# The verdict read between two feed-forwards, the last attention steps in another order, and an exit by channel halves

### What does this kernel compute?

```python
x = x + 0.5 * ffn(layernorm(x))       # w_gate, w_up (1376 x 512), w_down (512 x 1376), ternary
h = layernorm(x)
x = x + h + attention(h)              # for each of 512 positions l: 8 x 8 scores over 256 channels
x = x + 0.5 * ffn(layernorm(x))

ffn(x):  gate, up = (x / 128) @ w_gate.T, (x / 128) @ w_up.T
         q = trunc(clip(silu(gate) * up * 128, -128, 127)); return trunc(clip(q @ w_down.T * 128, -128, 127))
attention(q): prob = softmax(q q^T / sqrt(c)) over the batch; return prob q
```

### What does the change do?

All engines read the verdict in another place: ScalarE and VectorE before the second feed-forward, GpSimd before its part of it, SyncE before the stores of the last block, and TensorE at its end. VectorE makes the verdict's row maximum before the attention loop, and GpSimd turns it into the verdict at the end of its grouping steps. In the last attention steps VectorE masks the last scores ahead of the softmax of the step before, and the statistics of two steps come after the last softmax; TensorE makes the messages of step NK-2 one channel half before and one after turning the last probabilities; ScalarE loads the Silu table after the copy of the last turned probabilities and not before it. At the exit, tiles go in the order 0, 2, 1, 3: messages, statistics, aggregates and the reciprocal root are made for one channel half and then for the other, with the addition of eps on VectorE. The first gate tile's high part is made in two halves of 256 columns, and the up tile's high part goes before both low parts. The first block of the second feed-forward stands outside the loop on every engine. The clock-keeping matmuls at the exit are 7 and not 10.

```diff
+    BY_HALF = [c + CC * n for c in range(CC) for n in range(ST // CC)]
+    IN_ORDER = list(range(ST))
...
-            if f == 0:
-                body(f, 0, True, False)
-            with eng.Fori(1 if f == 0 else 0, NB - 1) as j:
+            body(f, 0, f == 0, False)
+            with eng.Fori(1, NB - 1) as j:
                 body(f, j, False, False)
...
+        def read_verdict(m, eng):
+
+            if m.ternary:
+                eng.wait_ge(m.s.verdict, 1)
+                return eng.value_load(verdict[0:1, 0:1], min_val=0, max_val=P * H)
...
-            with sp.Fori(0, NB) as j:
+            with sp.Fori(0, NB - 1) as j:
                 store(j)
+            other = read_verdict(m, sp)
+            store(NB - 1)
             sp.wait_ge(s.stored, 16 * NT)
+            return other
...
+            def gate_high_of_half(blk, c):
+
+                pe.wait_ge(s.x_hi, ST * blk + ST // CC * (c + 1))
+                halves = [t.rearrange("p (n c k) -> p c n k", c=CC, k=P)[:, c] for t in
+                          [bank[GATE_BANK][:, 0, :]] + [m.xt[0][:, k, :] for k in range(KC)]]
+                for k in range(KC):
+                    last = nc.tensor.matmul(halves[0], m.w[0][:, k, 0:P], halves[1 + k],
+                                            start=(c == 0 and k == 0),
+                                            stop=(not m.ternary and c == CC - 1 and k == KC - 1))
+                return last
+
+            def first_gate_up_after_attention():
+
+                unit = NB * IT
+
+                def sweep(which, part, start, stop):
+                    w = m.w_half[which] if part else m.w[which]
+                    for k in range(KC):
+                        last = nc.tensor.matmul(bank[UP_BANK if which else GATE_BANK][:, 0, :], w[:, k, 0:P],
+                                                m.xt[part][:, k, :], start=(start and k == 0),
+                                                stop=(stop and k == KC - 1))
+                    return last
+                pe.wait_ge(s.silu_done, unit)
+                gate_high_of_half(NB, 0)
+                gate = gate_high_of_half(NB, 1)
+                pe.wait_ge(s.inter_done, unit)
+                up = sweep(1, 0, True, not m.ternary)
+                if m.ternary:
+                    pe.wait_ge(s.x_lo, ST * (NB + 1))
+                    gate = sweep(0, 1, False, True)
+                gate.then_inc(s.gate_ready, 1)
+                if m.ternary:
+                    up = sweep(1, 1, False, True)
+                up.then_inc(s.up_ready, 1)
...
             steps_of_attention(pe, attend)
+            turn_values(NK - 1, 1)
             turn_probs(NK - 2, 0)
-            turn_values(NK - 1, 1)
+            messages(NK - 2, 0, [0])
             turn_probs(NK - 1, 1)
-            messages(NK - 2, 0)
+            messages(NK - 2, 0, [1])
             messages(NK - 1, 1)
-            keep_clock(10)
-            turn_x(NB)
+            keep_clock(7)
+            turn_x(NB, BY_HALF)
+            first_gate_up_after_attention()
             blocks(pe, 1, ffn_block)
+            return read_verdict(m, pe)
...
             keep_values(NK - 1, 1)
+            keep_probs(NK - 1, 1)
             load_table(ACT.Silu)
-            keep_probs(NK - 1, 1)
-            for st in range(ST):
-                keep_x(NB, st)
+            for n, st in enumerate(BY_HALF):
+                keep_x(NB, st, n)
+            other = read_verdict(m, act)
             blocks(act, 1, ffn_block)
+            return other
...
+                if isinstance(k, int) and k == NK - 3:
+                    mask_scores(k + 2, b)
+                    softmax(k + 1, 1 - b)
+                    add_messages(k, slice(0, B))
+                    return
...
             def norm_after_attention():
 
                 first = ST // CC
-                add_messages(NK - 1, slice(0, first))
-                step_stats(NK - 1)
-                for st in range(ST):
-                    dve.wait_ge(s.step_stats, ST * (NK - 1) + st + 1)
-                    nc.vector.bn_aggr(ln_mv[:, st, :], step_st[:, st, :]).then_inc(s.ln_aggr, 1)
-                for st in range(ST):
-                    ln_apply(NB, st, slice(st, st + 1))
+                for c in range(CC):
+                    tiles = BY_HALF[first * c:first * (c + 1)]
+                    add_message(NK - 1, c, slice(0, first))
+                    dve.wait_ge(s.msg_added, CC * (NK - 1) + c + 1)
+                    for st in tiles:
+                        step_stats_of(NK - 1, st)
+                    for n, st in enumerate(tiles):
+                        dve.wait_ge(s.step_stats, ST * (NK - 1) + first * c + n + 1)
+                        nc.vector.bn_aggr(ln_mv[:, st, :], step_st[:, st, :]).then_inc(s.ln_aggr, 1)
+                    ln_add_eps(slice(c, ST, CC), ST * NB + first * (c + 1), 1 + c)
+                for n, st in enumerate(BY_HALF):
+                    ln_apply(NB, st, slice(st, st + 1), n, 1 if n < first else len(PARTS))
                 if m.ternary:
-                    for st in range(ST):
-                        keep_x_rest(NB, st)
+                    for n, st in enumerate(BY_HALF):
+                        keep_x_rest(NB, st, n)
                 add_messages(NK - 1, slice(first, B))
...
             mask_scores(1, 1)
+            if m.ternary:
+
+                nc.vector.tensor_reduce(worst[:, 0:1], viol[:, :], AX.X, ALU.max).then_inc(s.worst_row, 1)
             steps_of_attention(dve, attend)
+            softmax(NK - 1, 1)
+            step_stats(NK - 4)
             step_stats(NK - 3)
-            softmax(NK - 1, 1)
             add_messages(NK - 2, slice(0, B))
             step_stats(NK - 2)
             norm_after_attention()
-            if m.ternary:
-
-                nc.vector.tensor_reduce(worst[:, 0:1], viol[:, :], AX.X, ALU.max).then_inc(s.worst_row, 1)
             dve.wait_ge(s.msg_added, CC * (NK + 1))
+            other = read_verdict(m, dve)
             blocks(dve, 1, ffn_block)
-            if m.ternary:
-                dve.wait_ge(s.worst_all, 1)
-                nc.vector.tensor_copy(verdict[:, :], worst[:, 1:2]).then_inc(s.verdict, 1)
+            return other
...
-            rstd_ln(NB)
             if m.ternary:
                 pool.wait_ge(s.worst_row, 1)
                 nc.gpsimd.partition_all_reduce(worst[:, 1:2], worst[:, 0:1], P, RMAX).then_inc(s.worst_all, 1)
+                pool.wait_ge(s.worst_all, 1)
+                nc.gpsimd.tensor_copy(verdict[:, :], worst[:, 1:2]).then_inc(s.verdict, 1)
+            for c in range(CC):
+                pool.wait_ge(s.ln_eps, len(PARTS) * NB + (len(PARTS) if c else 1))
+                nc.gpsimd.tensor_tensor(ln_rs[:, c::CC], ln_ve[:, c::CC], minus_half[:, c::CC],
+                                        ALU.pow).then_inc(s.ln_rstd, c + 1)
+            other = read_verdict(m, pool)
             with pool.Fori(1, NB) as j:
                 rstd_ln(NB + j)
+            return other
...
 
-            program(ternary, eng)
-            eng.wait_ge(ternary.s.verdict, 1)
-            other = eng.value_load(verdict[0:1, 0:1], min_val=0, max_val=P * H)
+            other = program(ternary, eng)
             with eng.If(other > 0):
                 program(general, eng)
```

More of the change, by code:

```diff
@@ L370, in turn_weights, with turn_x @@
                     turn_weight(slot)
-            def turn_x(blk):
-                for st in range(ST):
-                    n = ST * blk + st
-                    pe.wait_ge(s.ln_done, n + 1)
+            def turn_x(blk, sts=IN_ORDER):
+                for n, st in enumerate(sts):
+                    pe.wait_ge(s.ln_done, ST * blk + n + 1)
                     if st < 2:
@@ L454, in ffn_block @@
                 blk = NB * f + j
-                for i in range(IT):
+                done = 1 if f and isinstance(j, int) and j == 0 else 0
+                for i in range(done, IT):
                     if first and m.ternary:
@@ L496, in turn_probs, with messages @@
                 last.then_inc(s.turned_prob, 1)
-            def messages(k, b):
+            def messages(k, b, channels=range(CC)):
                 pe.wait_ge(s.value_copied, CC * (k + 1))
                 pe.wait_ge(s.prob_copied, k + 1)
-                for c in range(CC):
+                for c in channels:
                     at_least(pe, s.msg_added, CC * (k - 1) + c + 1)
@@ L561, in keep_weights, with keep_x @@
                     keep_weight(slot)
-            def keep_x(blk, st):
-                act.wait_ge(s.turned_x, ST * blk + st + 1)
+            def keep_x(blk, st, n=None):
+                act.wait_ge(s.turned_x, ST * blk + (st if n is None else n) + 1)
                 nc.scalar.activation(m.xt[0][:, :, P * st:P * st + P], quarters(TURN_BANKS[st]),
@@ L719, in ln_aggregate, with ln_add_eps, ln_apply @@
                 nc.vector.bn_aggr(ln_mv[:, st, :], ln_st[:, st, :]).then_inc(s.ln_aggr, 1)
-            def ln_apply(blk, st, tile):
-                n = ST * blk + st
```

(27 more changed lines are left out.)

### What did one profiled run look like?

The page is one execution under the profiler, slowest core; times in us unless marked ns, Lnnn a source line. Parts: engine busy times, 40 slices in busy tenths (PEclk is TensorE's granted clock), DMA queues, the critical chain, the costliest instruction groups (busy, mean ns, idle before and its releaser), DMA issues.

```text
span 494.6 us, 7783 instructions
## 1 busy us (share of the span) xinstructions
PE 471.5 (95%) x2413; PEld 295.7 (60%) x2421; DVE 310.1 (63%) x628; ACT 349.1 (71%) x640; POOL 91.9 (19%) x153
## 2 busy tenths in 40 slices
PE   6999999999999999996998899999999999999992
PEld 3666646665666556643998656656665566556650
DVE  6456658777878766679688754556545655553433
ACT  3888777888788878773667356686667666767673
POOL 4431801442143303064220211000100010000000
PEclk9999999999999999998999999999999999999998
DMA  8992421221122200000000000001000200020002
GB/s 284 356 315 72 137 93 44 66 84 38 28 79 66 55 1 0 1 1 1 1 0 2 0 2 0 1 16 69 0 0 0 85 0 0 0 87 1 1 0 89
DMA packets 22320, 25.68 MB, mean 52 GB/s; under 512 B 2448, under 2 KB 12688, under 8 KB 22288
## 3 DMA queue, kind: packets, MB, share of 16 engines
q1 hardware_dynamic: 22288, 25.30, 16.4%
HBM read 21.10 MB, written 4.19 MB: 51 GB/s over the span
## 4 chain that ended last, share of the span: by engine, by line
PE 89%; DVE 4%; ACT 3%; issue 1%; DMA 1%; POOL 1%; SPq 0%; ACTq 0%; DVEq 0%; POOLq 0%
PE bank L419 64%; PE bank L434 14%; PE bank L478 3%; PE bank L505 2%; PE bank L387 2%; PE bank L365 1%; DMA stage<-in_L_ffn_w_up_dram 1%; PE bank L487 1%; DVE doubled L767 1%; ACT stage L659 1%; DVE x_res L797 1%; PE bank L495 1%; POOL ln_rs L1010 0%; DVE h_st L731 0%; SPq L297 0%
## 5 line engine op out<-in xcount | busy, mean ns | idle before, releaser
L776 DVE SCALAR_TENSOR_TENSOR inter<-bank,up_scale,inter 128x512 f32<-128x512 f32 (+1 forms) x88 | 66.0, 750 | 100.5 <-PE bank L419 100.1
L767 DVE SCALAR_TENSOR_TENSOR doubled<-signs,inter 128x512 int16<-128x512 int8 (+1 forms) x120 | 85.1, 709 | 54.2 <-ACT signs L610 28.6
L419 PE MATMUL bank<-t_xhi,t_wup 128*128 128x512 f32 (+1 forms) x352 | 112.0, 439 | 0.0
L419 PE MATMUL bank<-t_xhi,t_wgate 128*128 128x512 f32 (+1 forms) x352 | 98.8, 402 | 0.8 <-ACT t_xhi L566 0.8
L583 ACT ACTIVATE signs<-inter 128x512 int8<-128x512 f32 (+1 forms) x88 | 55.3, 629 | 53.0 <-DVE inter L776 52.3
L419 PE MATMUL bank<-t_xlo,t_hgate 128*128 128x512 f16 (+1 forms) x352 | 91.3, 382 | 0.0
L419 PE MATMUL bank<-t_xlo,t_hup 128*128 128x512 f16 (+1 forms) x352 | 90.4, 379 | 0.0
L589 ACT ACTIVATE ints<-doubled 128x512 int8<-128x512 int16 (+1 forms) x120 | 75.3, 627 | 17.0 <-DVE doubled L767 16.5
L419 PEld LDWEIGHTS bank<-t_xhi,t_wup 128*128 128x128 f32 (+1 forms) x352 | 65.6, 186 | 20.7
L434 PE MATMUL bank<-t_wdown,stage 128*128 128x512 bf16 (+1 forms) x344 | 75.8, 379 | 0.5
L419 PEld LDWEIGHTS bank<-t_xhi,t_wgate 128*128 128x128 f32 (+1 forms) x352 | 64.4, 186 | 16.4 <-issue 1.0
(11 more groups left out here) (74 smaller groups left out, 448.6 us busy)
## 6 DMA issues: line engine op xcount, KB each, us to landing
stage<-in_L_ffn_w_gate_dram SPq DMA_DIRECT2D x20, 256.0 KB, 6.0
stage<-in_L_ffn_w_up_dram SPq DMA_DIRECT2D x20, 256.0 KB, 4.0
stage<-in_L_ffn_w_down_dram SPq DMA_DIRECT2D x20, 256.0 KB, 4.7
out_dram<-x_res SPq DMA_DIRECT2D x16, 256.0 KB, 2.1
x_res<-in_L_attn_x_dram SPq DMA_DIRECT2D x3, 1024.0 KB, 9.6
x_res<-in_L_attn_x_dram SPq DMA_DIRECT2D x4, 256.0 KB, 3.8
stage<-in_L_ffn_w_gate_dram SPq DMA_DIRECT2D x2, 192.0 KB, 6.2
stage<-in_L_ffn_w_up_dram SPq DMA_DIRECT2D x2, 192.0 KB, 5.0
```

What stands on the lines that cost most here:

```text
L419: last = nc.tensor.matmul(to[0:isz[i], 0, :], w[:, k, P * i:P * i + isz[i]], m.xt[part][:, k, :], start=(opens and k == 0), stop=(closes a ...
L767: nc.vector.scalar_tensor_tensor(doubled[0:n, p, :], signs[0:n, p, :], -0.5, inter[0:n, p, :], ALU.mult, ALU.add).then_inc(s.doubled, 1)
L776: nc.vector.scalar_tensor_tensor(inter[0:n, i % 2, :], bank[UP_BANK + i % 2][0:n, 0, :], up_scale[0:n, i:i + 1] if m.ternary else 2.0, int ...
```

### What were the times without the change?

| | before |
|---|---|
| time, median of 3 runs | 497.1 us (495.61 to 497.55) |
| the profiled execution: time; span | 497.21 us; 494.6 us |
| TensorE busy | 471.5 us (95%) |
| VectorE, ScalarE, GpSimd busy | 310.1, 349.1, 91.9 us |
| share of the chain that ended last | TensorE 89%, VectorE 4%, ScalarE 3%, GpSimd 1% |
| last transfers of the output, issue to landing | 2.1 us (median of 16) |
| granted TensorE clock over the span | 0.988 |

### What happened to the run time?

Change in run time: -1.1%.

The changed kernel took 491.45 us (median of 4 runs, 491.1 to 491.75), against 496.91 us for the kernel before (median of 4 runs, 495.61 to 497.55). The ratio is 0.9889, with a 95% interval of 0.9869 to 0.991, so the change gained 5.5 us where 3.7 were forecast.

A forecast was written before the change was run, and what follows sets the result against it. The prediction took the chain through the attention's exit, then TensorE's gapless second feed-forward and the closing tail, as the bound: 2.5 us (exit) + 1.2 us (SyncE's read) = 3.7 us off 497.1, giving 493.4 us, range 491.6 to 495.7.

The forecast's parts named there:

- That the second feed-forward follows its start one to one: Second feed-forward: TensorE runs without a gap from 283.21 us, so whatever starts that sweep earlier moves the end with it.
- The exit, 2.5 us: Attention's exit: three pieces come off the chain, 2.5 us together, with the first gate matmul at about 280.7 us.
- The Silu table behind the last copy of probabilities: Attention's exit, ScalarE: copying before the table load frees up to 1.5 us, of which 0.9 us was counted, an estimate.
- The first gate tile in halves, with its new order: Start of second feed-forward: both high parts first let TensorE start 0.6 us earlier relative to the copies, without meeting the low part.
- one root less on GpSimd: Attention's exit: three reciprocal roots become two, eps added on VectorE; one root and its hand-over less, about 1.0 us.
- The tail, 1.2 us for SyncE's read: Kernel's end: SyncE's read after the last store, put at a third of 3.7 us, 1.2 us, between 0 and 3.7.
- The branch, taken as a cost that stays: Kernel's end: of the 3.7 us of read, branch and closing, the branch stays; only the read is taken off.
- Span and time taken as one: Whole kernel: gains read from the trace, whose span closes at 494.6 us, summed to 3.7 us and taken off 497.1.
- Reads and unrolled code stopping TensorE at the second feed-forward's start: Second feed-forward's start: cold code stops TensorE several microseconds, exit gains little, kernel takes 500; slower by over 0.5%: 0.06.

### Why was the prediction off?

The measured outcome, 5.5 us less, has three causes of similar size, and no single one carries it. The exit from the attention, from a point inside its last steps to where TensorE sets the pace of the second feed-forward again, became 2.3 us shorter (44.20 to 41.94). The reads and branches of the verdict left the end of the kernel, TensorE's first of all, worth 2.0 us of span in a kernel in which the verdict alone was moved (491.7 against 493.7). And the part of the time outside the recorded span fell by 1.8 us (3.5 to 1.7). They add up to 6.1 us, against 5.5 measured with an interval of about 4.5 to 6.5. The prediction had the first, 1.2 us for the second by a wrong path, and nothing of the third; the result lies 0.15 us below its range of 491.6 to 495.7.

- **That the second feed-forward follows its start one to one: right.** The sweep's end came 2.67 us earlier and the last addition 2.66. About 0.35 of this had come before the attention's last steps, where nothing was changed; kernels with the same program up to there differ by 0.9 us at that point (258.11 to 259.05).
- **The exit, 2.5 us: near, at 2.26, and near in part by luck.** The Silu table behind the last copy of probabilities gave 0.43 us (with the table put back ahead of the copy the exit is 42.37), where 0.9 were counted. The first gate tile in halves, with its new order, gave 0.47 (42.41 without it), where 0.6 were counted. The last maximum of scores came 0.31 us earlier, seen from the same point in the loop, which is where the earlier masking acts; the sum had nothing for it. What is left, 2.26 - 0.31 - 0.43 - 0.47 = 1.05 us, falls to the normalization by channel halves, with one root less on GpSimd, and the order of the messages; 1.0 was counted for the root. This part was not run by itself, and it has a rival: the kernel before with only the second feed-forward's first block taken out of the loop already has an exit 0.33 us shorter, by a last root of 0.54 us instead of 0.86, while in the changed kernel with its gate tile whole the loop makes no difference (42.42 against 42.41).
- **The tail, 1.2 us for SyncE's read: the step that failed.** The forecast was that SyncE's read behind the last store is what leaves the end. The prediction followed SyncE, the engine that waits for the last store, and took the 3.7 us behind the store as its read, branch and closing. SyncE arrived at the program's end at 492.1 us. TensorE arrived at 494.3: it could read the verdict only at 488.9, needed 0.8 us for that, and its branch over the unused general program took 4.12 us. VectorE and ScalarE arrived after SyncE too, at 493.4 and 492.9. With TensorE's read alone made late in the changed kernel, the tail, from the last addition to the end of the span, went from 3.2 to 5.1 us and the time to 493.0 us; with SyncE's read alone made late it went to 4.0 us and the time to 492.0. So SyncE's read is worth 0.8 us and not 1.2, and in the kernel before it was worth nothing, since three engines ended after it.
- **The branch, taken as a cost that stays: wrong.** It stayed in the program but left the chain, because TensorE now takes it at 479.5 us, while its last matmuls still run.
- **Span and time taken as one: the second miss.** The sum was made in the trace's span and taken off the measured time. Of the 5.5 us about 1.8 lie outside the span, and taking the second feed-forward's first block out of the loop gained mainly that part in the kernel before (497.05 to 494.91 us, of which 1.8 outside the span). The profile before told of it only in that its time was 497.21 and its span 494.6 us. One more fetch of instructions after the last record marks the two kernels with the long part; that it is the cause is not shown.
- **Reads and unrolled code stopping TensorE at the second feed-forward's start: it did not happen.** With the verdict alone moved, the exit took 44.24 us against 44.20, and the changed kernel with its gate tile whole took 491.9 us with the first block in the loop and 492.2 with it outside.

### What carries over to other kernels?

At the end of a kernel, list when each engine arrives at the last barrier, not only the one that waits for the last store; here the chain of waits ended with the last work, at 488.8 us, and did not show the branch that ran to 494.2. Look at the second and third to arrive as well, for they bound what moving the last one can gain. A value that decides on a branch over much code is best made and read by every engine while work is still in flight. Of a gain of five microseconds out of five hundred, 1.8 lay outside the recorded span here, so compare the time less the span before giving the whole to an edit.

### What did the runs show of the hardware?

- A conditional branch over the general program held TensorE's sequencer for 3.4 to 4.15 us in all ten kernels, while on the other four engines the record of the same branch lasts 0.05 to 0.06 us. Two of those lose time just behind it: in the kernel before, ScalarE branches at 489.98 and arrives at 492.94, VectorE at 490.12 and 493.37. Six fetches of instructions start between 490.9 and 494.0 us there. The Trainium skill (Runtime: NRT & Kernel Launch, Instruction fetch mechanics) says that a taken branch whose target is outside the fetched window waits for a DMA of the target; this trace agrees, with those fetches. Which fetch belongs to which engine is not recorded. The Trainium skill (Advanced Engine Details and Errata, Control Flow Timing) puts a compare-and-branch at about 108 ns; the records here are 45 to 63 ns on four engines and 3.37 to 4.15 us on TensorE, whose record seems to hold the fetch.
- Reading one integer of SBUF into a register took 0.47 to 0.55 us in all ten kernels where no output store was in flight, and 0.66 to 0.83 us where one was. It does not take several readers for the longer time: when four engines read at once beside a store (488.9 us in the kernel before) they took 0.76 to 0.83 us, with the exit alone changed 0.66 to 0.67 us, and single readers beside a store took 0.74 to 0.75 us (SyncE at 437.8 us in the changed kernel: 0.75) and 0.71 us (TensorE with its read made late).
- The last store took 2.1 us from issue to landing in the three kernels in which all engines branched about 1 us or more after its issue, and 2.8 us in the seven in which ScalarE and VectorE branched before its issue. Fetches of instructions then fall into the store (in the changed kernel it ran from 486.18 to 488.95, and fetches start at 487.2 and 488.0). Whether they slow it was not tried; it would be 0.7 us that the moved verdict gave back.
